# Denominators in the buffer of k, and another order of GpSimd's products in block 0

### Which function is being tuned?

```python
def step(carry, kv_t):                 # per sequence, over its 128 steps, 256 channels
    aa, bb, pp = carry
    ww = u + kt;  q = jnp.maximum(pp, ww)
    e1 = jnp.exp(pp - q);  e2 = jnp.exp(ww - q)
    y_t = (e1 * aa + e2 * vt) / (e1 * bb + e2)      # numerator / denominator
    ...                                # aa, bb decay and take in kt, vt
x = x + jnp.tanh(g_xattn[0]) * wkv(time_decay, time_first, layernorm(x), ctx_2048)   # x1; v is ctx_2048
h = layernorm(x)                       # 2048 tokens, 16 experts, width 176, the best 6 weighted
y = sum over e of cw[:, e] * ((silu(h @ w_gate[e].T) * (h @ w_up[e].T)) @ w_down[e].T)
x = x + jnp.tanh(g_ffn[0]) * y
```

### What does the change do?

The buffer of k by tokens (`xk`) and that of the denominators become one (`xk_den`), and the second exponentials keep theirs (`e2_cw`), which is no longer overwritten by the denominators. The denominators' wait for GpSimd's product with the second exponentials goes; the load of the next k waits for the quotients instead. In block 0 the denominators stand a step sooner, the inverses are spread from step 17 on, and GpSimd weighs v by the first exponentials at steps 16 and 17 and by the second at 18 and 19. The steps of the later blocks stay.

```diff
     "k_normalise_1": (11, 2), "k_normalise_2": (12, 2), "k_normalise_3": (12, 2), "exps": (13, 4), "own_exps": (15, 4), "turn_k": (14, 4),
-    "new_sums_0": (15, 5), "new_sums_1": (15, 5), "load_x": (15, 6), "weigh_new_0": (16, 6), "weigh_new_1": (17, 6),
-    "denominator_0": (17, 7), "denominator_1": (18, 7), "weigh_0": (18, 7), "weigh_1": (19, 7), "first_steps": (18, 7),
-    "weighed_sums_0": (19, 8), "weighed_sums_1": (20, 8), "numerator": (21, 10), "quotient_0": (22, 11),
+    "new_sums_0": (15, 5), "new_sums_1": (15, 5), "load_x": (15, 6), "weigh_new_0": (18, 6), "weigh_new_1": (19, 6),
+    "denominator_0": (16, 7), "denominator_1": (17, 7), "weigh_0": (16, 7), "weigh_1": (17, 7), "first_steps": (20, 7),
+    "weighed_sums_0": (18, 8), "weighed_sums_1": (19, 8), "numerator": (21, 10), "quotient_0": (22, 11),
...
-INVERT = ({18: (0,), 19: (1,), 20: (2, 3), 21: (4, 5), 22: (6, 7)},
+INVERT = ({17: (0,), 18: (1,), 19: (2,), 20: (3, 4), 21: (5,), 22: (6, 7)},
           {8: (0,), 9: (1, 2), 10: (3,), 11: (4, 5), 12: (6, 7)})
...
-        xk = sb("xk", [P, RUNS, CH])
+        xk_den = sb("xk_den", [P, CC * TOK])
...
-        e2_den = sb("e2_den", [P, CC * TOK])
+        e2_cw = sb("e2_cw", [P, CC * TOK])
...
+        xk = tokm(xk_den)
...
                     act.wait_ge(k_turned.sem, k_turned.at(u - 1))
+                    if u > 2:
+                        act.wait_ge(y_ready.sem, y_ready.at(u - 1))
                     load_xk(UNITS[u][0])
...
             def denominator(u, c):
                 dve.wait_ge(sum_b.sem, sum_b.at(u, c + 1))
                 dve.wait_ge(e2_ready.sem, e2_ready.at(u, c + 1))
-                dve.wait_ge(ev2_ready.sem, ev2_ready.at(u, c + 1))
-                nc.vector.tensor_tensor(runs(e2_den)[:, c, :, 1:STEPS], runs(b_h)[:, c, :, 0:STEPS - 1],
-                                        runs(e2_den)[:, c, :, 1:STEPS], ALU.add).then_inc(den_ready.sem, 1)
+                nc.vector.tensor_tensor(runs(xk_den)[:, c, :, 1:STEPS], runs(b_h)[:, c, :, 0:STEPS - 1],
+                                        runs(e2_cw)[:, c, :, 1:STEPS], ALU.add).then_inc(den_ready.sem, 1)
```

More of the change, by code:

```diff
@@ L340, in store_cw @@
                 sp.wait_ge(cw_copied.sem, cw_copied.at(u))
-                sp.dma_start(cw_rows[b, :, t0:t0 + w], e2_den[0:EXPERTS, t0:t0 + w]).then_inc(cw_stored.sem, 16)
+                sp.dma_start(cw_rows[b, :, t0:t0 + w], e2_cw[0:EXPERTS, t0:t0 + w]).then_inc(cw_stored.sem, 16)
             def spread_cw(n):
@@ L460, in spread_cw @@
                     pe.wait_ge(cw_copied.sem, cw_copied.at(u))
-                    mm = nc.tensor.matmul(spread_of(n), of_expert[:, j // 2, j % 2 * P:(j % 2 + 1) * P], e2_den[0:EXPERTS, t0:t0 + w],
+                    mm = nc.tensor.matmul(spread_of(n), of_expert[:, j // 2, j % 2 * P:(j % 2 + 1) * P], e2_cw[0:EXPERTS, t0:t0 + w],
                                           start=True, stop=True)
@@ L602, in own_exps @@
                 for c in range(CC):
-                    nc.scalar.activation(chan(e2_den)[:, c, :], ps_mix[:, c, :], ACT.Exp,
+                    nc.scalar.activation(chan(e2_cw)[:, c, :], ps_mix[:, c, :], ACT.Exp,
                                          bias=u_min[:, c:c + 1]).then_inc(e2_ready.sem, 1)
@@ L616, in head_exps @@
                 for c in range(CC):
-                    nc.scalar.activation(half(e2_den, u, c), ps_mix[:, c, t0:t0 + w], ACT.Exp,
+                    nc.scalar.activation(half(e2_cw, u, c), ps_mix[:, c, t0:t0 + w], ACT.Exp,
                                          bias=u_min[:, c:c + 1]).then_inc(e2_copied.sem, 1)
@@ L628, in keep_cw @@
                 act.wait_ge(cw_turned.sem, cw_turned.at(u))
-                nc.scalar.copy(e2_den[0:EXPERTS, t0:t0 + w], ps_mix[0:EXPERTS, 0, 0:w]).then_inc(cw_copied.sem, 1)
+                nc.scalar.copy(e2_cw[0:EXPERTS, t0:t0 + w], ps_mix[0:EXPERTS, 0, 0:w]).then_inc(cw_copied.sem, 1)
             def first_steps(u):
@@ L812, in weigh_v_new @@
                 pool.wait_ge(x1_new.sem, x1_new.at(u - 1))
-                nc.gpsimd.tensor_tensor(chan(num_y)[:, c, :], chan(e2_den)[:, c, :], chan(v_a)[:, c, :],
+                nc.gpsimd.tensor_tensor(chan(num_y)[:, c, :], chan(e2_cw)[:, c, :], chan(v_a)[:, c, :],
                                         ALU.mult).then_inc(ev2_ready.sem, 1)
@@ L824, in head_weigh_new @@
                 pool.wait_ge(e2_copied.sem, e2_copied.at(u, c + 1))
-                nc.gpsimd.tensor_tensor(half(num_y, u, c), half(e2_den, u, c), half(v_a, u, c),
+                nc.gpsimd.tensor_tensor(half(num_y, u, c), half(e2_cw, u, c), half(v_a, u, c),
                                         ALU.mult).then_inc(ev2_ready.sem, 1)
@@ L994, in invert @@
                 dve.wait_ge(den_ready.sem, den_ready.at(u, c + 1))
-                part = chan(e2_den)[:, c, i * STEPS + 1:(i + 1) * STEPS]
+                part = chan(xk_den)[:, c, i * STEPS + 1:(i + 1) * STEPS]
                 ins = nc.vector.reciprocal(part, part)
@@ L1015, in quotient @@
                 nc.vector.tensor_tensor(runs(num_y)[:, :, i0:i1, 1:STEPS], runs(num_y)[:, :, i0:i1, 1:STEPS],
-                                        runs(e2_den)[:, :, i0:i1, 1:STEPS], ALU.mult).then_inc(y_ready.sem, i1 - i0)
+                                        runs(xk_den)[:, :, i0:i1, 1:STEPS], ALU.mult).then_inc(y_ready.sem, i1 - i0)
             def new_x1(u, i0, i1):
```

### What does the profiler show before the change?

The page is one execution under the profiler, slowest core; times in us unless marked ns, Lnnn a source line. Parts: engine busy times, 40 slices in busy tenths (PEclk is TensorE's granted clock), DMA queues, the critical chain, the costliest instruction groups (busy, mean ns, idle before and its releaser), DMA issues.

```text
span 421.4 us, 5843 instructions
## 1 busy us (share of the span) xinstructions
PE 397.8 (94%) x1990; PEld 334.2 (79%) x1990; DVE 247.3 (59%) x487; ACT 183.2 (43%) x326; POOL 200.3 (48%) x170
## 2 busy tenths in 40 slices
PE   1699999898999999999999999999999999999996
PEld 0579988786788888887888888888888888888884
DVE  5888555599635445998536535997536423233332
ACT  5563757635446237233445247233445232322321
POOL 4895666877952232942423333844323332323322
PEclk9999999999999999999999999999999999999999
DMA  7546243335210532321211532322112322212111
GB/s 235 178 121 197 88 128 87 114 121 172 95 68 13 162 125 66 121 73 53 76 51 59 166 103 70 106 75 71 55 51 60 114 72 60 75 51 75 59 66 51
DMA packets 22446, 39.86 MB, mean 95 GB/s; under 512 B 3392, under 2 KB 6496, under 8 KB 22416
## 3 DMA queue, kind: packets, MB, share of 16 engines
q1 hardware_dynamic: 17104, 28.47, 21.3%
q10 hardware_dynamic: 5312, 11.01, 8.3%
HBM read 37.24 MB, written 2.23 MB: 94 GB/s over the span
## 4 chain that ended last, share of the span: by engine, by line
PE 52%; DVE 1%; DVEq 0%; issue 0%
PE ps_y L382 6%; PE ps_y L379 6%; PE ps_y L378 6%; PE ps_gate L378 6%; PE ps_gate L379 6%; PE ps_up L378 5%; PE ps_gate L382 5%; PE ps_up L379 5%; PE ps_up L382 5%; PE ps_mix L438 1%; DVE x_x L1024 0%; PE ps_mix L427 0%; PE ps_mix L417 0%; PE ps_mix L399 0%; PE ps_mix L446 0%; DVE x_x L1076 0%
## 5 line engine op out<-in xcount | busy, mean ns | idle before, releaser
L837 POOL TENSOR_TENSOR a_lo<-a,a_hi 128x512 fp32r<-128x512 f32 (+1 forms) x98 | 123.7, 1263 | 204.3 <-ACT a_hi L723 204.1
L1090 DVE TENSOR_TENSOR ps_up<-a,ps_up 128x512 f32<-128x512 f32 (+1 forms) x92 | 59.9, 651 | 132.9 <-PE ps_up L382 99.8
L723 ACT CAST a_hi<-a 128x512 fp32r<-128x512 f32 (+1 forms) x98 | 56.6, 577 | 181.7 <-DVE a L1093 175.2
L378 PE MATMUL ps_gate<-h_hi,w_hi 128*128 128x512 f32 (+1 forms) x196 | 73.3, 379 | 0.8 <-ACT a L710 0.3
L378 PE MATMUL ps_y<-a_hi,w_hi 128*128 128x512 f32 (+1 forms) x196 | 71.4, 369 | 0.8 <-ACT a_hi L723 0.8
L378 PE MATMUL ps_up<-h_hi,w_hi 128*128 128x512 f32 (+1 forms) x196 | 71.5, 369 | 0.0
L379 PE MATMUL ps_gate<-h_hi,w_lo 128*128 128x512 f32 (+1 forms) x196 | 71.2, 368 | 0.0
L379 PE MATMUL ps_up<-h_hi,w_lo 128*128 128x512 f32 (+1 forms) x196 | 71.2, 368 | 0.0
L379 PE MATMUL ps_y<-a_hi,w_lo 128*128 128x512 f32 (+1 forms) x196 | 71.1, 367 | 0.0
L710 ACT ACTIVATE a<-ps_gate 128x512 f32<-128x512 f32 (+1 forms) x98 | 54.0, 552 | 32.3 <-PE ps_gate L382 30.5
L1093 DVE TENSOR_TENSOR a<-ps_up,cw_b 128x512 f32<-128x512 f32 (+1 forms) x92 | 59.8, 650 | 8.1 <-DMA cw_b<-cw_rows 5.1
(11 more groups left out here) (108 smaller groups left out, 392.0 us busy)
## 6 DMA issues: line engine op xcount, KB each, us to landing
cw_b<-cw_rows SPq DMA_DIRECT2D x29, 256.0 KB, 3.2
w_raw<-w_all ACTq DMA_DIRECT2D x12, 384.0 KB, 3.9
w_raw<-w_all SPq DMA_DIRECT2D x10, 384.0 KB, 3.6
cw_b<-cw_rows SPq DMA_DIRECT2D x14, 224.0 KB, 2.9
cw_b<-cw_rows SPq DMA_DIRECT2D x14, 192.0 KB, 3.0
cw_b<-cw_rows SPq DMA_DIRECT2D x14, 160.0 KB, 2.5
cw_b<-cw_rows SPq DMA_DIRECT2D x17, 128.0 KB, 2.8
out<-x_x SPq DMA_DIRECT2D x8, 256.0 KB, 4.5
```

What stands on the lines that cost most here:

```text
L378: nc.tensor.matmul(dst, w[0], m_hi, start=start, stop=False)
L723: nc.scalar.copy(a_hi[:, n % 2, 0:w], a32[:, n % 2, 0:w]).then_inc(a_hi_ready.sem, 1)
L837: nc.gpsimd.tensor_tensor(a_lo[:, n % 2, 0:w], a32[:, n % 2, 0:w], a_hi[:, n % 2, 0:w].bitcast(F32), ALU.subtract).then_inc(a_lo_ready.sem, 1)
L1090: nc.vector.tensor_tensor(up, a, up, ALU.mult).then_inc(gu_ready.sem, 1)
```

### How long did it take before?

| what | value |
|---|---|
| median of 3 runs | 423.34 us (423.23 to 423.55) |
| profiled execution | 423.15 us, its span 421.4 us |
| TensorE matmul busy | 397.8 us (94%) |
| VectorE busy | 247.3 us (59%) |
| GpSimd busy | 200.3 us (48%) |
| ScalarE busy | 183.2 us (43%) |

### What did the forecast say?

TensorE was taken to set the time, with only its idle time to win. 2.5 + 0.5 - 0.4 = 2.6 us at most, taken as 2.3 for stretching beside GpSimd, gave 421.0 us, range 419.9 to 422.4.

### What happened to the run time?

Change in run time: -0.72%.

The changed kernel takes 420.54 us (median of 14 runs, 419.83 to 422.7) against 423.06 us for the kernel before beside it: a ratio of 0.9928, with a 95% interval of 0.9906 to 0.9951. By the medians it is faster by 2.5 us; the ratios in this document are not quotients of the two medians (that would be 0.9941 here), and the two can differ by some tenths of a per cent. The profiled execution took 420.31 us, its span 418.4 us instead of 421.4.

A forecast was written before the change was run, and what follows sets the result against it.

The forecast's parts named there:

- 2 to 3 us ahead: Block 0: VectorE expected 2 to 3 us ahead when it comes to x1, about what TensorE's 2.5 us wait needs.
- 2.5 for this wait: Block 0: TensorE's wait for the new x1, 2.5 of 3.0 us in all, was to go.
- 0.5 in block 1: Later blocks: only the denominators' wait goes, which should take the other 0.5 us of TensorE's wait for x1.
- 0.4 for a tile that comes later: Block 0: the tile behind the first denominator now stands behind the exponentials; its rounding slips by some 0.4 us.
- no wait for GpSimd's product, and a step sooner: Block 0: denominators no longer wait for GpSimd and come a step sooner; the first ends near 76.4 instead of 77.90.
- the second one taking 0.69 us: Block 0: second denominator ends 0.69 us after the next tile instead of at 82.06; it took 2.21 us before.

### Why was the prediction right, and where its reason was not?

**The time and its main cause.** 421.0 us was forecast, 420.54 was measured, against 423.06 for the kernel before. The cause of the gain is that VectorE now finishes x1 of the next block 3.1 us sooner in block 0 (31.16 us instead of 34.25 after a wait that both kernels have), so TensorE, which sets the time, no longer idles 2.46 us there. About half of that lead is that VectorE's two denominators take 1.37 us instead of 2.90, since GpSimd, its products in another order, no longer works beside them. The step of the prediction that VectorE would be 2 to 3 us ahead against a wait of 2.5 us held. TensorE's stretch from the turn of x1 to its next gate product fell from 3.46 to 0.79 us, 2.67 us. The forecast's sum was 2.5 for this wait + 0.5 in block 1 - 0.4 for a tile that comes later; in the profiled executions the three were 2.67, 0.72 and 0.43 us.

**Why VectorE is ahead: the step that failed.** The prediction put the lead down to the denominators: no wait for GpSimd's product, and a step sooner, with the second one taking 0.69 us. That they would be done early came true. Of the lead of 3.1 us, 1.5 is the denominators' own time (0.69 + 2.21 us before, 0.69 + 0.68 now), 1.0 is less idle time of VectorE (3.19 + 1.10 + 0.25 us before, 2.54 + 0.71 + 0.32 now), and most of the rest is a shorter numerator and shorter scans. But the reason given does not bring this about. With the wait alone taken away and all steps of block 0 left as they were, x1 came 0.19 us sooner and the time did not change (ratio 0.9995, 0.9974 to 1.0015): after the first denominator VectorE had to wait 2.54 us for the next tile's silu in any case, and the second still took 2.06 us. With the second denominator a step sooner as well x1 came 0.58 us sooner, and the two took 2.37 us, with GpSimd's product of the second exponentials beside them. The rest is what the prediction passed over: the new order of GpSimd's products, with the scans over them a step sooner, added 1.7 us to that, the spread of the inverses 1.1 us, both together 3.0 us. That the time came out as forecast is in part luck, since the early denominators hang on edits to which the prediction gave no part.

What the new order does can be read from the kernel with both denominators sooner, with the old and with the new order. The denominators fall from 2.37 to 1.29 us, since GpSimd weighs v by the first exponentials while the second ones are still being made, and is then idle; that is 1.1 of the 1.7 us. The scans fall from 3.20 to 2.83 us together. The scan's wait of 1.29 us for GpSimd goes too, but VectorE now waits 1.94 us instead of 0.86 for the next tile's silu, so its idle time falls by 0.2 us only. The spread of the inverses puts work into that idle time: with the old order it filled the 0.86 us ahead of the tile. Which of the products' step and the scans' step does more was not tried apart.

Here is that product in the changed kernel, with the tile before and after it, on GpSimd:

```profile
73.91 0.74 POOL L841 TENSOR_TENSOR a_lo<-a,a_hi 128x256 fp32r<-128x256 f32 x1
74.61 1.29 POOL L823 TENSOR_TENSOR e_h<-e_h,v_a 128x512 f32<-128x512 f32 x1
77.94 0.74 POOL L841 TENSOR_TENSOR a_lo<-a,a_hi 128x256 fp32r<-128x256 f32 x1 [2.04 <-ACT a_hi L727]
```

It starts at 74.61, when the second exponentials are not yet there (VectorE waits for them until 75.93), and GpSimd idles 2.04 us after it, which is when the denominators run undisturbed.

**The second denominator's 2.21 us.** The prediction counted on 0.69 us for the second denominator instead of 2.21, and so it came, but it did not say why it had been long. It was no wait but GpSimd working: with the wait gone and the steps unchanged it still took 2.06 us and ended 0.56 us behind GpSimd's split of weights; with that split moved to another step it took 0.99 us, and the scan that the split then met 2.33 us instead of 1.56; in the changed kernel, where GpSimd is idle until 77.94, it took 0.68 us. The Trainium skill, "SBUF — State Buffer", section "SBUF: two separate sides", says that VectorE and GpSimd share a pair of ports that one of them holds for a whole instruction, which bears on VectorE's operations with two inputs in SBUF. The traces agree: the denominator, with two such inputs, ends 0.56 us after GpSimd's instruction, near its own 0.68, while a reciprocal, with one input, took 0.94 us beside GpSimd as elsewhere.

**The price.** The tile held behind the first denominator was forecast to cost 0.4 us. TensorE's next gate product came 0.43 us later, and with that one denominator put back behind the tile it came at its old place, with no wait for x1 back (419.79 us, a ratio of 0.9895 with an interval of 0.9860 to 0.9931, which overlaps the change's 0.9906 to 0.9951). So the term was right, and by the trace the first denominator's place in front of the tile is the part of the change that pays nothing. TensorE's own wait moved, from the rounding (0.84 us) to the tile's product (1.56 us).

**Block 1.** The forecast 0.5 us was 0.72 us, and was put down to the lost wait. What the traces show there is another collision, of the last operation of x1 with GpSimd's remainder of a tile, first before, then after the change:

```profile
195.77 1.88 DVE L1024 SCALAR_TENSOR_TENSOR x_x<-num_y,g_tanh,x_x 128x512 f32<-128x512 f32 x1
195.81 1.28 POOL L837 TENSOR_TENSOR a_lo<-a,a_hi 128x512 fp32r<-128x512 f32 x1 [2.61 <-ACT a_hi L723]
```

```profile
193.33 0.75 DVE L1027 SCALAR_TENSOR_TENSOR x_x<-num_y,g_tanh,x_x 128x512 f32<-128x512 f32 x1
193.38 1.84 POOL L841 TENSOR_TENSOR a_lo<-a,a_hi 128x512 fp32r<-128x512 f32 x1 [2.62 <-ACT a_hi L727]
```

They start within 0.05 us of each other, and one of the two is stretched: VectorE's before, GpSimd's after. Of the seven kernels without the denominators' wait, the changed one and six with other steps in block 0, all with the same steps in this block, four have the short operation of 0.75 us, and their turn takes 0.79 us up to the next gate product. Three still have 1.88 or 1.89 us: TensorE waited 0.36 us for it in one of them and not in the other two, where it came to the turn later after that operation's start; their stretches are 1.37, 0.96 and 0.92 us instead of 1.51. So the lost wait alone does not remove the stretched operation. What decides which engine goes first was not tried, and the cause of the 0.72 us stays open.

### What carries over to other kernels?

A wait that ends on an engine counts for what the engine can do next: with the wait alone gone, VectorE's idle time ahead of the first denominator fell from 3.19 to 1.75 us, and x1 came only 0.19 us sooner, because the tile behind it waited for something else. When two engines feed each other beside a busy third one, look not only at which product the later engine needs first, but at which operations of the two run side by side: work moved into the one engine's idle time also clears the time after it for the other. An operation whose duration is three times that of its twin is to be read against the other engine's timeline at that moment before it is called a wait.

### What did the runs show of the hardware?

TensorE's clock falls in some executions after short idle times, in others not. In the kernel with the old steps and the split moved, TensorE was idle 2.33 us ahead of the second half of the turn. Its windows (us; busy of PE, PEld, DVE, ACT, POOL; granted clock; DMA share, GB/s):

```profile
104.00:105.00 1.00, 0.00 (x0) 0.00 (x0) 1.00 (x1) 0.00 (x0) 1.00 (x2) 1.00 0.85 159
105.00:106.00 1.00, 0.72 (x5) 0.72 (x6) 0.97 (x3) 0.00 (x0) 1.00 (x1) 0.77 0.86 302
106.00:107.00 1.00, 1.00 (x4) 0.81 (x4) 0.56 (x1) 0.41 (x1) 0.91 (x1) 0.50 0.10 37
...
108.00:109.00 1.00, 1.00 (x4) 0.71 (x4) 0.00 (x0) 0.21 (x1) 1.00 (x2) 0.53 0.50 174
109.00:110.00 1.00, 1.00 (x6) 0.83 (x5) 0.00 (x0) 1.00 (x2) 1.00 (x1) 1.00 0.05 16
```

The share of 0.50 is the lower level, 1.2 GHz of 2.4. From the next gate product to the end of the span this execution took 1.48 us more than the one with the split at its old step (421.5 - 105.84 against 421.0 - 106.82), which had an idle time of 2.44 us at the same place and whose mean clock over the span shows 1.000. In this execution the lower clock cost about 1.5 us on top of the idle time; what decides whether the clock falls is not shown. Of the 14 runs of the changed kernel the two with a mean granted clock of 0.990 took 422.2 and 422.7 us, the others, at 0.998 or more, 419.83 to 421.31.
